# Turning diagonal blocks and their inverses by products with the identity, with a new deal of the steps of the second attention

## The edit

The two round trips through memory are replaced. `turn_blocks` multiplies columns of `dg` with slices of the identity, so that the blocks appear in PSUM with one block per partition; VectorE scales them into `blk` (before, GpSimd did that). `turn_inverse` does the same for the inverses, and VectorE copies them into `xt`. That is 88 + 40 + 64 + 64 = 256 products per batch. The steps are dealt anew: halves at 11 to 14 (13 to 16 before), `REST` at 16 to 22 (17 to 24), `SOLVE` from 24 (27), `ATTEND` at 32 to 35 (35 to 39), `PROJECT` at 37 (41). The first batch's scores wait for the keys' 12 transfers, and the query scores for the other 6; before, they waited for all 18.

```diff
         def spread_slots(sp, b):
-            for m in range(3):
+            for m in (LK, RK, LQ):
...
+                          .then_inc(queries_in[b % 2] if m == LQ else keys_in[b % 2], 16)
...
-        FACTORS, TURN_S, S_IN = 9, 9, 10
-        HALVES = {13: range(0, 4), 14: range(4, 8), 15: range(8, 12), 16: range(12, 15)}
-        REST = {17: STEPS[0:1], 18: STEPS[1:2], 19: STEPS[2:3] + STEPS[4:5], 20: STEPS[3:4], 21: STEPS[5:6], 22: STEPS[6:7],
-                23: STEPS[7:8], 24: STEPS[8:9]}
-        SOLVE = {27 + s: s for s in range(BLOCKS1)}
-        INVERT_DEN, TURN_DEN, OUT_DEN, WEIGH_O, PROJECT, ADD = 35, 36, 37, 40, 41, 41
-        ATTEND = {35: range(0, 3), 36: range(3, 6), 37: range(6, 9), 38: range(9, 12), 39: range(12, 16)}
+        FACTORS, TURN_S, S_IN, TURN_BLOCKS, SCALE_BLOCKS = 9, 9, 10, (9, 10), (10, 11)
+        HALVES = {11: range(0, 4), 12: range(4, 8), 13: range(8, 12), 14: range(12, 15)}
+        REST = {16: STEPS[0:1], 17: STEPS[1:2] + STEPS[4:5], 18: STEPS[2:4], 19: STEPS[5:6], 20: STEPS[6:7], 21: STEPS[7:8],
+                22: STEPS[8:9]}
+        TURN_INVERSE, OUT_INVERSE = (19, 23), (20, 23)
+        SOLVE = {24 + s: s for s in range(BLOCKS1)}
+        ATTEND = {32 + n: range(4 * n, 4 * n + 4) for n in range(4)}
+        INVERT_DEN, TURN_DEN, OUT_DEN, WEIGH_O, PROJECT, ADD = 32, 33, 34, 36, 37, 37
...
+        LEFT = (range(0, 6), range(6, HB))
+        of_bank = lambda bank, at, rows, n: k.ps[:, bank, at:at + rows * n].rearrange("p (n r) -> p n r", r=n)
+        lower_turned = of_bank(7, 2 * BLOCK, HB, HB)
+        left_turned = of_bank(7, 2 * BLOCK + HB * HB, len(LEFT[0]), BLOCK), of_bank(7, 0, len(LEFT[1]), BLOCK)
+        inverse_turned = of_bank(6, 0, HB, BLOCK), of_bank(7, 0, HB, BLOCK)
...
-                blocks_out(0)
-                blocks_in(0)
-                for b in range(B):
...
-                    sp.wait_ge(inverted, b + 1)
-                    sp.dma_start(dy[b].rearrange("g i t q c r -> q (g i t) (c r)"),
-                                 inv.rearrange("p c r -> p (c r)")).then_inc(dy_out, 16)
...
+                def turn_blocks(b, part):
+                    if part == 0:
+                        pe.wait_ge(diag_out, 8 * (HN // 2) * (b + 1))
+                    else:
+                        pe.wait_ge(scaled, 2 * b + 1)
+                    columns = dg[:].rearrange("p g i t c -> p c (g i t)")
+                    for q in range(P // BLOCK):
+                        rows = slice(BLOCK * q, BLOCK * (q + 1))
+                        for c in range(HB, BLOCK) if part == 0 else ():
+                            pe.matmul(lower_turned[rows, c - HB, :], columns[:, c, :], k.ident[:, BLOCK * q + HB:BLOCK * (q + 1)],
+                                      start=True, stop=True, skip_group_check=True)
+                        for n, c in enumerate(LEFT[part]):
+                            last = pe.matmul(left_turned[part][rows, n, :], columns[:, c, :], k.ident[:, rows], start=True,
+                                             stop=True, skip_group_check=True)
+                    last.then_inc(blk_turned, 1)
+
+                def turn_inverse(b, half):
+                    if half == 0:
+                        pe.wait_ge(d_done, b + 1)
...
+                    else:
+                        pe.wait_ge(inverted, b + 1)
...
+                    rows_of = inv.rearrange("p c r -> p r c")
+                    blocks = k.ident[:].rearrange("p (q g i t) -> p g i t q", q=P // BLOCK, g=4, i=HN // 4)
+                    for g in range(4):
+                        for r in range(HB):
+                            last = pe.matmul(inverse_turned[half][BLOCK * g:BLOCK * (g + 1), r, :], rows_of[:, HB * half + r, :],
+                                             blocks[:, g, :, :, :], start=True, stop=True, skip_group_check=True)
+                    last.then_inc(inv_turned, 1)
...
+                def scale_blocks(b, part):
+                    dve.wait_ge(blk_turned, 2 * b + part + 1)
+                    if part == 0:
+                        dve.wait_ge(s_in, b + 1)
+                        dve.tensor_tensor(blk[:, HB:BLOCK, HB:BLOCK].rearrange("p r c -> p c r"), lower_turned,
+                                          s_of_block(b)[:, HB:BLOCK].rearrange("p (c r) -> p c r", c=1)
+                                          .broadcast_to([P, HB, HB]), ALU.mult)
+                    some = LEFT[part]
+                    dve.tensor_tensor(blk[:, :, some[0]:some[-1] + 1].rearrange("p r c -> p c r"), left_turned[part],
+                                      s_of_block(b).rearrange("p (c r) -> p c r", c=1).broadcast_to([P, len(some), BLOCK]),
+                                      ALU.mult).then_inc(scaled, 1)
+
+                def out_inverse(b, half):
+                    dve.wait_ge(inv_turned, 2 * b + half + 1)
+                    dve.tensor_copy(xt[b % 2][:].rearrange("p i s (h r) -> p h r (i s)", h=2)[:, half, :, :], inverse_turned[half])\
+                       .then_inc(xt_set, 1)
```

More of the change, by code:

```diff
@@ L1091, in attention1 @@
         wo = tmp("wo", [P, KC, C], F32)
-        de = nc.dram_tensor("a1_de", (B, P // BLOCK, 4, HN // 4, TPB, BLOCK, BLOCK), F32, kind="Internal").ap()
         dqk = nc.dram_tensor("a1_dqk", (2, HD, HN // 2, 2, 2, S), F32, kind="Internal").ap()
         def spread_slots(sp, b):
-            for m in range(3):
+            for m in (LK, RK, LQ):
                 for a, part in enumerate((0, 1, 0) if m == RK else (0, 0, 1)):
@@ L1101, in spread_slots @@
                         rows = turned[b][part][:, min(m, 1), i, :] if b < B - 1 else dqk[part, :, :, min(m, 1), i, :]
-                        sp.dma_start(lt[b % 2][first:first + HD, m, :, :].bitcast(F32), rows).then_inc(slots_in[b % 2], 16)
-        dy = nc.dram_tensor("a1_dy", (B, 4, HN // 4, TPB, P // BLOCK, BLOCK, BLOCK), F32, kind="Internal").ap()
+                        sp.dma_start(lt[b % 2][first:first + HD, m, :, :].bitcast(F32), rows)\
+                          .then_inc(queries_in[b % 2] if m == LQ else keys_in[b % 2], 16)
         w_in, w_split, const_set = sem("w_in"), sem("w_split"), sem("const_set")
@@ L1108, in attention1 @@
         qk_turned, high_out, low_out = sem("qk_turned"), sem("high_out"), sem("low_out")
-        qk_out, slots_in = sem("qk_out"), [sem("slots_in0"), sem("slots_in1")]
+        qk_out, keys_in, queries_in = sem("qk_out"), [sem("keys_in0"), sem("keys_in1")], [sem("queries_in0"), sem("queries_in1")]
         done_step, scored, maxed, exped = sem("step"), sem("scored"), sem("maxed"), sem("exped")
@@ L1113, in attention1 @@
                                                    sem("s_in"))
-        de_out, blk_in, inverted, dy_out = sem("de_out"), sem("blk_in"), sem("inverted"), sem("dy_out")
-        xt_in = [sem("xt_in0"), sem("xt_in1")]
+        blk_turned, inverted, inv_turned, xt_set = sem("blk_turned"), sem("inverted"), sem("inv_turned"), sem("xt_set")
         v_in = sem("v_in")
@@ L1361, in diagonal @@
                     if n == 0 and b >= 1:
-                        pool.wait_ge(de_out, 16 * 4 * b)
+                        pool.wait_ge(blk_turned, 2 * b)
                     for q in range(P // BLOCK):
@@ L1372, in _ @@
                         diagonal(b, n)
[L1374 to L1377, removed]
                     if b == B - 1:
                         continue
-                    pool.wait_ge(scaled, b + 1)
+                    pool.wait_ge(scaled, 2 * (b + 1))
                     if b >= 1:
-                        pool.wait_ge(dy_out, 16 * b)
+                        pool.wait_ge(inv_turned, 2 * b)
                     for j in range(HB - 1):
@@ L1392, in _ @@
             def _(sp):
[L1393 to L1403, removed]
                 spread_slots(sp, 1)
@@ L1412, in _ @@
                 sp.wait_ge(qk_out, 16 * 2)
-                blocks_out(0)
-                blocks_in(0)
-                for b in range(B):
-                    if b + 2 < B:
-                        sp.wait_ge(scored, PAIRS1 * (b + 1))
-                        spread_slots(sp, b + 2)
-                    sp.wait_ge(inverted, b + 1)
-                    sp.dma_start(dy[b].rearrange("g i t q c r -> q (g i t) (c r)"),
-                                 inv.rearrange("p c r -> p (c r)")).then_inc(dy_out, 16)
[L1422 to L1431, removed]
+                for b in range(B - 2):
+                    sp.wait_ge(scored, PAIRS1 * (b + 1))
+                    spread_slots(sp, b + 2)
             @block.tensor
@@ L1439, in scores @@
                     if n == 0:
-                        pe.wait_ge(slots_in[b % 2], 16 * 18 * (b // 2 + 1))
+                        pe.wait_ge(keys_in[b % 2], 16 * 12 * (b // 2 + 1))
+                    if n == HN // 2:
+                        pe.wait_ge(queries_in[b % 2], 16 * 6 * (b // 2 + 1))
                     left, right = lt[b % 2][:, LK if kind == KK else LQ, :, :], lt[b % 2][:, RK, :, :]
@@ L1487, in turn_s @@
```

(54 more changed lines are left out.)

## The program it belongs to

```python
def _L1_attn_ref(hidden_states, Wq, Wk, Wv, Wb, bb, Wo):   # H = 16 heads, D = 16
    ...                                        # q, k, v, beta from the tokens; rope on q and k
    s = jnp.einsum('bihd,bjhd->bhij', k, k) * scale
    ...                                        # strictly lower part only
    e = jnp.exp(s - m)
    p = e / denom
    L = p * beta.transpose(0, 2, 1)[..., None]
    A = L + jnp.eye(T, dtype=L.dtype)[None, None]
    u = jax.scipy.linalg.solve_triangular(A, v.transpose(0, 2, 1, 3), lower=True)
    sc = jnp.einsum('bihd,bjhd->bhij', q, k) * scale
    ...                                        # causal mask
    attn = jax.nn.softmax(sc, axis=-1)
    o = jnp.einsum('bhij,bhjd->bihd', attn, u).reshape(B, T, HID)
    return o @ Wo
```

## Baseline

| | |
|---|---|
| median of three runs | 1078.21 us |
| profiled execution, own time / span | 1077.23 / 1075.5 us |
| granted TensorE clock, mean | 0.845 of full |
| busy over the span: TensorE, VectorE, ScalarE, GpSimd | 837.8, 631.4, 414.9, 324.3 us |
| loop of the second attention, 516 to 762 us (246 us): TensorE, VectorE, ScalarE, GpSimd busy | 190.6, 135.6, 148.9, 103.9 us |
| of it 516 to 571 us: TensorE, ScalarE busy; granted clock | 40.65, 43.87 us; 0.91 |
| of it 626 to 681 us: TensorE, VectorE busy; granted clock | 48.63, 34.84 us; 0.72 |
| 808 to 824 us: TensorE, VectorE busy | 2.54, 1.53 us |

### Its profile

The page is one execution under the profiler, slowest core; times in us unless marked ns, Lnnn a source line. Parts: engine busy times, 40 slices in busy tenths (PEclk is TensorE's granted clock), DMA queues, the critical chain, the costliest instruction groups (busy, mean ns, idle before and its releaser), DMA issues. The chain is left out here.

```text
span 1075.5 us, 20423 instructions
## 1 busy us (share of the span) xinstructions
PE 837.8 (78%) x6998; PEld 584.6 (54%) x7011; DVE 631.4 (59%) x1605; ACT 414.9 (39%) x1146; POOL 324.3 (30%) x539
## 2 busy tenths in 40 slices
PE   7899513999999999919676598897763614999997
PEld 4799413566666666617454475565542404555554
DVE  3478497355344444235348356476684395788887
ACT  2443121333333333313688355465500043454444
POOL 0200101345544444324458243342000000344442
PEclk9999765999999999958899658588666755999999
DMA  4000271367554632234946450301202031243441
GB/s 148 6 2 1 72 233 47 93 150 190 115 150 103 149 51 46 35 91 63 165 86 70 79 91 11 71 3 36 46 2 40 2 107 59 74 126 123 131 121 49
DMA packets 99498, 87.05 MB, mean 81 GB/s; under 512 B 54198, under 2 KB 88118, under 8 KB 99158
## 3 DMA queue, kind: packets, MB, share of 16 engines
q1 hardware_dynamic: 90390, 73.22, 27.4%
q0 software_dynamic: 9024, 12.71, 6.9%
HBM read 61.85 MB, written 15.93 MB: 72 GB/s over the span
## 5 line engine op out<-in xcount | busy, mean ns | idle before, releaser
L873 PE MATMUL ps<-e_w,e_xgt 128*128 x376 | 158.2, 544 | 1.4 <-ACT e_xgt L924 1.4
L1597 ACT ACTIVATE a_e<-ps,a_nmax 128x128 f32<-128x128 f32 (+1 forms) x256 | 104.4, 423 | 98.9 <-DVE a_nmax L1640 98.2
L1640 DVE TENSOR_REDUCE a_nmax<-ps 128x2 f32<-128x256 f32 (+1 forms) x128 | 65.4, 552 | 76.7 <-PE ps L1454 76.0
L1880 POOL TENSOR_TENSOR e_wb<-e_staged,one 128x768 bf16<-128x768 f32 x44 | 64.6, 1467 | 133.3 <-PE ps L1972 133.3
L822 POOL DMA_INDIRECT e_total<-e_y,e_ids x47 | 74.6, 1586 | 76.1 <-ACT e_y L941 34.7
L814 POOL DMA_INDIRECT e_xg<-e_rows,e_ids x47 | 51.8, 1101 | 131.2 <-DVE e_ids L1030 125.1
L894 PE MATMUL ps<-e_w,e_ht 128*128 x376 | 89.5, 381 | 1.5 <-ACT e_ht L933 0.8
L873 PEld LDWEIGHTS ps<-e_w,e_xgt 128*128 128x128 f32 x376 | 68.3, 192 | 40.4 <-issue 38.1
L1466 PE MATMUL ps<-ident,a_e 128*128 128x128 f32 x384 | 70.4, 333 | 24.1 <-ACT a_et L1617 23.0
L2019 ACT ACTIVATE e_sg<-ps 128x512 bf16<-128x512 f32 x96 | 57.3, 597 | 77.6 <-PE ps L1989 66.5
L1027 DVE COPY e_id_back<-ps 128x2 f32<-128x2 f32 x47 | 7.5, 159 | 134.8 <-PE ps L852 134.8
(11 more groups left out here) (275 smaller groups left out, 1698.4 us busy)
## 6 DMA issues: line engine op xcount, KB each, us to landing
e_staged<-in_e_w SPq DMA_DIRECT2D x48, 384.0 KB, 3.0
a_lt<-a_et SPq DMA_DIRECT2D x54, 128.0 KB, 5.7
e_w<-in_e_gate SPq DMA_DIRECT2D x16, 384.0 KB, 3.7
e_w<-in_e_up SPq DMA_DIRECT2D x16, 384.0 KB, 4.7
e_w<-in_e_down SPq DMA_DIRECT2D x16, 384.0 KB, 4.9
a_lt<-a_dqk SPq DMA_DIRECT2D x18, 128.0 KB, 5.4
a_de<-a_dg SPq DMA_DIRECT2D x16, 128.0 KB, 6.0
a_blk<-a_de SPq DMA_DIRECT2D x4, 512.0 KB, 4.7
```

The costliest lines, as they stand in the source:

```text
L873: last = pe.matmul(k.ps[:, 2 * (b % 2) + m, 0:H0], xgt[:, b % 2, c, :], w[:, bass.ds(expert_of[b] % W0RING, 1), at:at + H0].rearrange("p a ...
L1597: last = act.activation(e[:, at % 2, i, cols], bank[:, cols], ACT.Exp, bias=nmax[:, kind, head + i, t:t + 1], accum_out=den[:, kind, b % 2 ...
L1640: dve.tensor_reduce(nmax[:, kind, head:head + 2, t], pair[:, :, cols], AX.X, ALU.max, negate=True)\
L1880: pool.tensor_tensor(self.w[:, j, :], self.staged[:, j, :], self.k.one[:].broadcast_to([P, WCOLS]), ALU.mult)\
```

## Measured

Run time went up by 4.8%.

The changed kernel takes 1126.01 us (median of four runs, 1122.08 to 1132.17), the kernel before beside it 1075.47 us: 1.0476 times the time, 95% interval 1.0409 to 1.0543. It is 50.5 us slower. The profiled execution took 1122.08 us, its span is 1120.3 us, and the mean granted clock of TensorE is 0.871.

What follows compares the result with a forecast made beforehand. The second attention's time was set by its 64-step loop, where TensorE, VectorE and ScalarE wait for each other, and the last batch's chain. Terms -20 - 13.5 - 3 + 6 + 23 gave about -8, taken as -12: 1066 us, range 1046 to 1088.

Steps and rivals of the forecast that it cites:

- 23 were forecast: Second attention: cost counted for the small products, half of them with VectorE's share, 23 us more.
- The gain after the loop: Last batch's chain after the loop: last solve starts about 23 us after it instead of 42.6, 20 us less.
- The waits in the loop: Loop of 64 steps: waits for inverses fall, 9.7 us in the first batch and 3.8 in the third, about 13.5.
- three solve steps: Third batch's solve: three steps move into the loop and add about 6 us.
- VectorE's new work: VectorE gains some 2.5 us of work per batch by estimate, 10 us in the loop.
- Another 3 us: Loop's start: about 3 of the 3.6 us that the first scores wait for their transfers fall away.
- half of the products would hide: TensorE, busy 48.6 of 55 us mid-loop: of some 43 us of products, only about half would add time.
- The prediction's other side: No products hide, loop grows some 50 us, about 1098 us; slower by over 1% had chance 0.20.

## Afterwards

### Why the prediction was wrong

The prediction was 1066 us, 12 us faster than before; measured were 1126 us, 50.5 us slower than the kernel before beside it. The main cause is the price of the 256 small products per batch, which turn the diagonal blocks and their inverses. They took 27.6 us per batch, 110 us in all, and stood in TensorE's queue ahead of the scores that VectorE and ScalarE waited for; the loop of steps grew from 256.5 to 317.0 us. With only 20 of the 256 left, and all else as changed, the kernel took 1036.5 us; the products thus cost about 89.5 us, where 23 were forecast. With the same products dealt in turn to the four groups of 32 output partitions, it took 1070.2 us, no different from before (0.9984, 0.9949 to 1.0018).

**The gain after the loop was right.** Forecast were 20 us, from the last solve's wait on a round trip through memory and an inversion that started late. With few products the part from the last maximum to the end of the stage fell from 79.9 to 59.0 us, 20.9 us. The change itself kept 12.1 of them; there the turning of the second half, after the inversion, took 6.9 us where it took 0.4 with few products, and VectorE waited another 3.5 us for the first half.

**The waits in the loop fell as forecast, and the loop gained more than that.** Forecast were 13.5 us less for the inverses and 6 us more for three solve steps that moved in, 7.5 us less in all, with VectorE's new work aside. With few products the loop fell by 17.7 us; the three solve steps don't show as a loss. Another 3 us were forecast at the loop's start. The 3.6 us wait there is gone, but the loop began at 519.4 us before, at 516.9 with the change and at 519.5 with few products, so this gain isn't shown. All of the change but the products was worth 35.6 us, where the terms give 30.5.

**That half of the products would hide was the second miss, and about as large.** Half of 110 us would be 55, 32 us more than the 23 that were counted; the other 34 us are products that didn't hide. 89.5 of 110 us showed in the time, four fifths. In the rotated order it was 33.7 us of some 52 (13.1 us in the first batch). The kernel has room for two steps of scores at a time, so a block of products longer than that lead stops VectorE and ScalarE: the step with the first part of the blocks took 13.9 us instead of 3.7, which is 10.2 us more for 9.6 us of products. The 23 itself doesn't follow from its terms: half of the 40 us for products and of 10 us for VectorE would be 25.

So the terms without the products were 5 us too small a gain, and the products cost 66 us more than forecast. The 89.5 and the 35.6 us are two differences to the same run with few products, measured beside kernels before whose medians differ by 3.3 us; the traces give 87.0 for the first. The prediction's other side, that no products hide because those to the same 32 output partitions don't overlap, named the mechanism, but took the price from the row whose products go to different groups, and so came to 1098 us.

### What to carry to other kernels

Before a trip through memory is replaced by many small products, price one product from a long run of the same form: the same output group as its neighbour or another, operands adjacent or strided, and with a count of the records that one product leaves. Turn the order of such products through the four groups of 32 output partitions, which alone made the changed kernel as fast as before. If the layout allows it, read both operands from adjacent elements; the runs that did so (1059.6 us with the rotated order) turned other elements than the right ones, so what such a layout costs elsewhere isn't measured. And put no block of products into an in-order queue that is longer than the lead of the engines behind it.

### What the runs showed of the hardware

- Products to the same 32 output partitions cost about twice those that go through the four groups in turn, both with strided operands (54 against 25 ns per record) and, at the full clock, with adjacent ones (30 against 16).
- In the same group a stride in one operand seems to be enough for the full price: the inverses' records stayed at 53 ns with an adjacent stationary operand and fell to 31 only when the identity was adjacent too. That edit also changed which columns of the identity each group reads, so the stride of the identity isn't shown to be the reason. In the rotated order, with a strided identity, they took 16 ns, as the blocks did with an adjacent one.
- The granted clock was higher in most of the loop with the products (0.93 against 0.72 from 626 to 681 us) and made the dear form no cheaper than 52 ns: the 80 records of the blocks took 4.17 us at 0.50 and 4.15 us at 1.00, and the 128 of half an inverse 6.87 us at 1.00. With both operands adjacent and the same group the clock did matter: 3.94 us for 128 records at 1.00, 6.06 us at 0.56. With rotated groups and a stride they took 3.20 us at 0.50 and 3.23 us at 1.00.
- Short products ran TensorE into gaps that no wait explains. The waits on "issue" before the products, in the kernel with the rotated order and adjacent stationary operands (us in total, times, longest):

```profile
PE ps L1475 <- issue: 5.9, 3, 2.3
PE ps L1499 <- issue: 3.0, 1, 3.0
PE ps L1480 <- issue: 2.2, 2, 2.0
```

With the rotated order alone they came to 3.6 us, and the changed kernel has none before its products. What the engine lacked there wasn't tried.
